# A selective-scan kernel on eight cores: scans and decays eight steps behind the early sums, boundary states of two groups added in one operation, sums ten pairs behind

## The chip, the cores and the metric

The kernel runs on the eight cores of one Trainium2 chip. Every core runs the same program on its own share of the data, and no core waits for another. The metric is the device time of one execution in microseconds, taken from the slowest core. A core has five engines with an instruction queue each, worked off in order: TensorE (PE, with its weight loads as PEld), VectorE (DVE), ScalarE (ACT), GpSimd (POOL) and SyncE (SP, which here issues the DMAs). They meet only at semaphores: an instruction that waits for one holds up all that stands behind it on its engine.

## The reference

For each of 4 batches of 512 positions and 512 channels, a state-space layer runs over a context of 256 features, its result is gated and added to `x`, and a layer norm and a matrix product with ternary weights follow:

```python
x = einsum('ed,bld->bel', in_proj_w, hidden)       # then a causal convolution of 4 taps
u = silu(conv(x) + conv_b)
x_dbl = einsum('ke,bel->bkl', x_proj_w, u)          # dt_lo (16 rows), B (16), C (16)
delta = softplus(dt_proj_w @ dt_lo + dt_proj_b)
# for each channel e and each of 16 states n, over the positions t:
state = state * exp(delta[t] * A[e, n]) + delta[t] * u[t] * B[t, n]
y[t] = sum over n of state * C[t, n]
y = (y + D * u) * silu(layernorm(x))
x = x + y
out = x + layernorm(x) @ ternary(weight).T + bias
```

## The kernel before

A core has one batch and one half of its 512 positions: its own 256, and before them the 256 of the other half (zero for the cores that own the first half). The 512 channels are 4 tiles of 128 (`et` 0 to 3). Each tile has 16 states, so there are 64 **steps** `k` (tile times state). Two steps are a **pair** (32 of them), four are a **group** (16 of them). Below, sum(k) is the early sum of step k, and scan(p), early drive (p) and y_sum(p) belong to pair p.

For the positions before its own half a core needs only the state at the border. The main loop makes it in each step as one sum:
- ACT makes `early_decay` (L456), an exponential of `reach`, the sum of `delta` from a position to the border;
- PE makes `early_drive` of a pair (L626), and may be two pairs ahead of DVE at most;
- DVE multiplies the two and sums them into one column of `start` (`sum_early`, L809).

For the core's own positions:
- POOL makes `drive` of a group (`make_drive`, L325), into a ring of four groups;
- DVE adds the border state to the first column of `drive` (`start_group`, L817);
- ACT makes `decay` (L470), two steps side by side in one bank of PSUM, in a ring of three pairs;
- DVE runs the recurrence of a pair as one scan (L830);
- the scanned states are multiplied by `c_rows` ("weighted"): by POOL a group at a time (`weight`, L339), for every fourth group (3, 7, 11, 15) by DVE a pair at a time (L843);
- PE adds the 16 states of a tile up in `y_sum` (`sum_states`, L647), behind a first product for `D * u` (`add_skip`, L634).

When `y_sum` of a tile is complete, DVE multiplies it by the gate (`take_y`, L856), POOL (tiles 0 and 1, L347) or DVE (tiles 2 and 3, L851) adds it to the transposed rows `x1T` (`add_residual`), and PE feeds `x1T` into the last matrix product (`feed`, L667) and transposes it back for the layer norm (`turn_x1`, L675). `y_sum` is one bank: `add_skip` of a tile waits until `take_y` of the tile before it is done.

The order on each engine is written out by hand, as numbers at the head of the file:
- Scans and decays stand four steps behind the early sums (`SCAN_LAG`, `DECAY_LAG`), and the sums on PE eight pairs behind the early drives (`SUM_LAG`); `SUMS_AT` replaces this for the last pairs.
- POOL makes `drive` of a group, then weights the group three before it (`WEIGHT_LAG`); `RESIDUAL_AT` says behind which group its two `add_residual` stand.
- `FEED_AT = (27, 31)`: behind the early drives of pair 27 and pair 31 PE feeds tile 0 and tile 1, and waits there for POOL's `add_residual` of that tile.
- Inside a tile the work for the next one is strewn in by state number: ACT makes its exponential and logarithm at states 6 and 7, DVE its `delta`, `du` and `reach` at states 7 to 9, ACT copies `own_delta` at state 11, behind DVE's `reach`.

In the first tile ACT also copies blocks of transposed weights (`ternary`, L493) that PE has turned (L659, L662); `copy_ternary(2)` stands just ahead of `early_decay` of step 8. In the second tile ACT makes the gate's sigmoid in four stages at steps 19, 21, 23 and 26.

Of the kernel before, what the change touches and what calls it, by code (L numbers as in the profile page):

```python
# [22 lines left out]
ALU = mybir.AluOpType  # L23
# [7 lines left out]
ET = DI // P  # L31
# [5 lines left out]
GN = 4  # L37
NP, NG = DS // PN, DS // GN
STEPS, PAIRS, GROUPS = ET * DS, ET * NP, ET * NG
# [2 lines left out]
DECAY_RING = 3  # L42
DRIVE_RING = 4
WEIGHTED_RING = 5
DECAY_LAG = 4
SCAN_LAG = 4
SUM_LAG = 8
WEIGHT_LAG = 3
DVE_GROUPS = (3, 7, 11, 15)
SPLIT_GROUP = GROUPS - 2  # L50
SUMS_AT = {28: (20, 21), 29: (22, 23), 30: (), 31: (24,), 32: (25,), 33: (26, 27)}
FEED_LATE_AT = 33
RESIDUAL_AT = (9, 13)
ROWS_ORDER = (("b", 0), ("b", 1), ("c", 0), ("b", 2), ("b", 3), ("c", 1), ("c", 2), ("c", 3))
RSTD_AT = 3
POOL_GATE_AT = (8, 10)
# [10 lines left out]


ACT_SLOT = {"exponent": 6, "logarithm": 7, "own_delta": 11, "copy_duT": 14}
DVE_SLOT = {"log_max": 7, "delta": 8, "du": 9, "reach": 9, "take_y": 14, "last_take_y": 12}  # L70

ACT_FIRST = {"own_delta": 1, "seed": 2, "ternary": {3: 1, 7: 2, 11: 3}}
SIGMOID_AT = (19, 21, 23, 26)
# [17 lines left out]
def build(nc, w_and_ctx_h, small_h, w_dt_h, w_ffn, rows, xT, b_ff, out):  # L91
    with ExitStack() as ctx:
        def sb(name, shape):
            return ctx.enter_context(nc.sbuf_tensor(name, shape, F32))

        def ps(name, shape):
            return ctx.enter_context(nc.psum_tensor(name, shape, F32))

        def sem(name):
            return ctx.enter_context(nc.semaphore(name))  # L100
# [49 lines left out]
        du = sb("du", [P, 2, L])  # L150
        duT = sb("duT", [P, 2, CH, P])
        reach = sb("reach", [P, 2, BEFORE])
# [4 lines left out]
        drive = sb("drive", [P, DRIVE_RING, GN, OWN])  # L157
# [22 lines left out]
        start = ps("start", [P, BANK])  # L180
# [58 lines left out]
        s_start = sem("s_start")  # L239
        s_drive = sem("s_drive")  # L240
        s_started = sem("s_started")
# [9 lines left out]
        s_x1T_late = sem("s_x1T_late")  # L251
# [24 lines left out]
        def place(k):  # L276

            return k // DS, k % DS, k // PN, k // GN
# [29 lines left out]
        def _(pool):  # L308
# [33 lines left out]
            def add_residual(et):  # L342

                pool.wait_ge(s_y, et + 1)
                if et == 0:
                    pool.wait_ge(ld_xT, 16)
                pool.tensor_tensor(x1T[:, et, :], x1T[:, et, :], y[:, et, :], ALU.add).then_inc(s_x1T, 1)  # L347
# [36 lines left out]
            for group in range(GROUPS + WEIGHT_LAG):  # L384
# [6 lines left out]
                if group >= WEIGHT_LAG:  # L391
                    weight(group - WEIGHT_LAG)
                if group in RESIDUAL_AT:
                    add_residual(RESIDUAL_AT.index(group))

# [6 lines left out]
        def _(act):  # L402
# [139 lines left out]

            for k in range(STEPS + DECAY_LAG):
                et, n, _, _ = place(k)
                if k < STEPS:
                    make_early_decay(k)
                if k >= DECAY_LAG:
                    make_decay(k - DECAY_LAG)
                if et + 1 < ET:
# [28 lines left out]
        def _(pe):  # L578
# [87 lines left out]
            def feed(t, e):  # L666
                pe.matmul(fed_banks[t], x1T[:, e, t * P:(t + 1) * P], ternary[:, e, :], start=(e == 0), stop=False)  # L667
# [5 lines left out]
            def turn_x1(t, e):  # L673
                bank = x1_banks[t][:, e * P:(e + 1) * P] if e < ET - 1 else y_sum[:, t * P:(t + 1) * P]
                last = pe.transpose(bank, x1T[:, e, t * P:(t + 1) * P], ident)  # L675
                if e == ET - 2:
                    last.then_inc(s_x1_turned, 1)
                if e == ET - 1:
                    last.then_inc(s_x1, 1)
# [23 lines left out]

            for pair in range(max(SUMS_AT) + 1):
                et, p = pair // NP, pair % NP
                if pair < PAIRS:
                    make_early_drive(pair)
                if et + 1 < ET:
                    if p == PE_SLOT["project_dt"]:
                        project_dt(et + 1)  # L710
                    if p == PE_SLOT["turn_du"]:
                        turn_du(et + 1)
                if et == 0 and p in PE_FIRST["ternary"]:
                    turn_ternary(*PE_FIRST["ternary"][p])
                for e, at in enumerate(FEED_AT):
                    if pair == at:
                        if e == 0:
                            pe.wait_ge(s_duT, ET)
                        pe.wait_ge(s_x1T, e + 1)
                        feed(0, e)  # L720
                if pair == SUM_LAG:
                    pe.wait_ge(s_ternary_copied, ET)
                    pe.wait_ge(s_diag_d, ET)
                if pair == FEED_LATE_AT:
                    pe.wait_ge(s_x1T_late, 1)
                    feed(0, ET - 2)
                for summed in SUMS_AT.get(pair, (pair - SUM_LAG,) if pair >= SUM_LAG else ()):
                    sum_states(summed)

            pe.wait_ge(s_started, GROUPS)  # L730
            for t in range(TT):
                for e in range(ET - 1):
                    turn_x1(t, e)
            feed(1, 0)
            for pair in range(SUMS_AT[max(SUMS_AT)][-1] + 1, PAIRS):
                sum_states(pair)
            feed(1, 1)
            pe.wait_ge(s_x1T_late, 2)
# [7 lines left out]
        def _(dve):  # L746
# [62 lines left out]
                dve.scalar_tensor_tensor(faded, faded, 1.0, driven, ALU.mult, ALU.mult,  # L809
                                         accum_out=start[:, k:k + 1]).then_inc(s_start, 1)  # L810

            def start_group(group):

                dve.wait_ge(s_start, GN * (group + 1))
                dve.wait_ge(s_drive, group + 1)
                first = drive[:, group % DRIVE_RING, :, 0]
                dve.tensor_tensor(first, start[:, GN * group:GN * (group + 1)], first, ALU.add).then_inc(s_started, 1)  # L817

            def scan(pair):
                group = pair // PG  # L820
                j = pair % PG * PN
                dve.wait_ge(s_decay, pair + 1)
                if pair % PG == 0:
                    dve.wait_ge(s_started, group + 1)
                state = decay[:, pair % DECAY_RING, :]
                if group not in DVE_GROUPS:
                    if group >= WEIGHTED_RING:
                        dve.wait_ge(s_summed, PG * (group - WEIGHTED_RING + 1))
                    state = weighted[:, group % WEIGHTED_RING, j:j + PN, :].rearrange("p n t -> p (n t)")
                dve.tensor_tensor_scan(state, decay[:, pair % DECAY_RING, :],  # L830
                                       drive[:, group % DRIVE_RING, j:j + PN, :].rearrange("p n t -> p (n t)"), 0.0,
                                       ALU.mult, ALU.add).then_inc(s_scan, 1)
# [14 lines left out]
            def add_residual(et):  # L847

                dve.wait_ge(s_y, et + 1)
                dve.wait_ge(ld_xT, 16)  # L850
                dve.tensor_tensor(x1T[:, et, :], x1T[:, et, :], y[:, et, :], ALU.add).then_inc(s_x1T_late, 1)  # L851

            def take_y(et):
                dve.wait_ge(s_summed, NP * (et + 1))
                dve.wait_ge(s_gate, et // 2 + 1)
                dve.tensor_tensor(y[:, et, :], y_sum[:, 0:OWN], gate[:, et, BEFORE:], ALU.mult).then_inc(s_y, 1)  # L856
# [44 lines left out]

            for k in range(STEPS + SCAN_LAG + 1):
                et, n, _, _ = place(k)
                if k < STEPS:
                    sum_early(k)
                if k >= SCAN_LAG and k - SCAN_LAG < STEPS:
                    lagged = k - SCAN_LAG
                    if lagged % GN == 0:
                        start_group(lagged // GN)
                    if lagged % PN == PN - 1:  # L910
                        scan(lagged // PN)
                if k > SCAN_LAG and (k - SCAN_LAG) % PN == 0:
                    pair = (k - SCAN_LAG) // PN - 1
                    if pair // PG in DVE_GROUPS:
                        weight(pair)
                if et + 1 < ET:
                    if n == DVE_SLOT["log_max"]:
                        log_max(et + 1)
                    if n == DVE_SLOT["delta"]:
                        round_off(et + 1)  # L920
                        make_delta(et + 1)
                    if n == DVE_SLOT["du"]:
                        make_du(et + 1)
                    if n == DVE_SLOT["reach"]:
                        make_reach(et + 1)
                if et == 0 and n == DVE_FIRST["diagonal"]:
                    dve.wait_ge(s_b_copied, 1)
                    dve.wait_ge(s_mask, 1)
                    diagonal(NG - 1)
                if et > 0 and k < STEPS and n == DVE_SLOT["take_y" if et < ET - 1 else "last_take_y"]:  # L930
                    take_y(et - 1)
                    if et == ET - 1:
                        add_residual(et - 1)

            for t in range(TT):
                dve.wait_ge(s_x1_turned, TT)
# [67 lines left out]
```

## Time and profile before

| | us |
|---|---|
| median of three runs | 124.01 (123.91 to 124.73) |
| the profiled execution | 123.91 |
| its span on the slowest core (core 3) | 122.1 |
| spans of the eight cores | 119.9 to 122.1 |
| PE busy in the span | 100.6 (82%) |
| DVE busy | 103.0 (84%) |
| ACT busy | 85.1 (70%) |
| POOL busy | 82.2 (67%) |

The span runs from the first to the last instruction of the core; the profiled execution is 1.8 us longer than the span. Busy shares are means over stages with different limits, so the views by time count for more: before 31 us the kernel loads, projects and convolves; from 31 to 114 us the main loop runs; behind that stand the last tile's gate, the layer norm's statistics and the output.

### The profile page before, as it was taken

To read this page: it belongs to the slowest core of one execution; us is meant where nothing else is said; L and a number is where in the kernel's file an instruction comes from. 1 tells how busy PE (TensorE), PEld (TensorE's weight loads), DVE (VectorE), ACT (ScalarE), POOL (GpSimd) and SP (SyncE) were. 2 spreads that over 40 slices of the span, in tenths; PEclk is the share of its full clock that TensorE was granted. 3 is DMA by queue.
4 is the path that set the end of the run, shared out by engine and by line. 5 is a ranking of instruction groups with operands and counts; after the bars stand their busy time and mean duration, and the time that the engine had idled before them with its cause. 6 is when DMAs were issued, how large, how long until landed. Compare 5 with 4: busy or idle time off the path is not lost. (4 is left out here: it accounts for less than half of the span.)

```text
span 122.1 us, 1578 instructions; the slowest of 8 cores (119.9 to 122.1 us)
## 1 busy us (share of the span) xinstructions
PE 100.6 (82%) x436; PEld 71.5 (59%) x436; DVE 103.0 (84%) x266; ACT 85.1 (70%) x197; POOL 82.2 (67%) x55
## 2 busy tenths in 40 slices
PE   6759988895999745997826999966899999999880
PEld 6314532494787534855524585844678788777530
DVE  2027981999969999995799999999999999999881
ACT  4024649995899769999997999961999897021110
POOL 0044000099592899999999999998999985565300
PEclk9999999999999999999999999999999999999999
DMA  3933892019989993000000000000000000000004
GB/s 99 198 126 62 250 281 94 11 21 146 309 118 251 404 255 139 0 0 5 0 0 0 0 3 0 0 3 0 0 0 3 5 0 0 3 0 0 0 0 172
DMA packets 3947, 9.03 MB, mean 74 GB/s; under 512 B 305, under 2 KB 1233, under 8 KB 3938
## 3 DMA queue, kind: packets, MB, share of 16 engines
q1 hardware_dynamic: 3938, 8.93, 27.6%
q8 instruction: 3, 0.05, 0.2%
q14 instruction: 6, 0.05, 0.1%
HBM read 8.37 MB, written 0.56 MB: 73 GB/s over the span
## 5 line engine op out<-in xcount | busy, mean ns | idle before, releaser
L626 PE MATMUL early_drive<-diag_b,duT 128*128 128x256 f32 x128 | 33.5, 388 | 10.7 <-DVE early_decay L809 8.6
L325 POOL TENSOR_TENSOR drive<-du,b_rows 128x1024 f32<-128x1024 f32 x16 | 38.2, 2397 | 4.3 <-DMA b_rows<-bc_scratch 3.8
L626 PEld LDWEIGHTS early_drive<-diag_b,duT 128*128 128x128 f32 x128 | 23.1, 190 | 17.0 <-DVE early_decay L809 10.1
L470 ACT ACTIVATE decay<-own_delta,a_pos 128x256 f32<-128x256 f32 x64 | 29.6, 465 | 4.6 <-DVE weighted L830 4.0
L647 PE MATMUL y_sum<-weighted,small 128*128 128x256 f32 x128 | 32.0, 381 | 0.7 <-POOL weighted L339 0.7
L456 ACT ACTIVATE early_decay<-reach,a_pos 128x256 f32<-128x256 f32 x64 | 31.8, 499 | 0.0
L339 POOL TENSOR_TENSOR weighted<-weighted,c_rows 128x1024 f32<-128x1024 f32 (+1 forms) x13 | 28.4, 2188 | 4.1 <-DVE weighted L830 4.1
L830 DVE TENSOR_TENSOR_SCAN weighted<-decay,drive 128x512 f32<-128x512 f32 x24 | 29.2, 1217 | 0.0
L647 PEld LDWEIGHTS y_sum<-weighted,small 128*128 128x128 f32 x128 | 23.9, 190 | 6.9 <-issue 2.2
L809 DVE SCALAR_TENSOR_TENSOR early_decay<-early_decay,early_drive 128x256 f32<-128x256 f32 x64 | 25.7, 412 | 2.3 <-ACT early_decay L456 2.1
L753 DVE SCALAR_TENSOR_TENSOR conv<-decay,small,conv 128x511 f32<-128x511 f32 (+2 forms) x9 | 6.6, 747 | 7.4 <-ACT conv L408 7.2
L830 DVE TENSOR_TENSOR_SCAN decay<-decay,drive 128x512 f32<-128x512 f32 x8 | 9.8, 1225 | 0.1
L379 POOL TENSOR_SCALAR neg_mean_w<-row_sum 128x4 f32<-128x4 f32 x1 | 0.2, 223 | 13.4 <-DVE abs_w L891 13.4
L809 DVE DVE_READ_ACCUMULATOR early_decay<-early_decay,early_drive 128x1 f32 x64 | 8.9, 139 | 0.0
L408 ACT ACTIVATE conv<-decay,small 128x512 f32<-128x512 f32 x3 | 2.3, 778 | 8.3 <-PE decay L590 8.3
L590 PE MATMUL decay<-w_and_ctx 128*128 128x512 f32 x12 | 6.0, 622 | 2.2 <-DMA w_and_ctx<-in_w_and_ctx 2.2
L441 ACT ACTIVATE own_delta<-proj 128x255 f32<-128x255 f32 x4 | 1.5, 383 | 7.0 <-DVE reach L798 6.3
L311 POOL TENSOR_TENSOR diag_b<-masked_ident,b_turned 128x1024 f32<-128x1024 f32 x3 | 5.6, 1896 | 0.4 <-ACT b_turned L532 0.4
L843 DVE TENSOR_TENSOR weighted<-decay,c_rows 128x512 f32<-128x512 f32 x8 | 5.6, 699 | 0.1
L375 POOL TENSOR_SCALAR masked_ident<-small 128x128 f32<-128x128 f32 x1 | 0.6, 611 | 7.3 <-DMA small<-in_small 7.3
L590 PEld LDWEIGHTS decay<-w_and_ctx 128*128 128x128 f32 x12 | 2.1, 193 | 5.6 <-DMA w_and_ctx<-in_w_and_ctx 4.2
L690 PE MATMUL proj<-u,small 128*48 128x512 f32 x8 | 4.2, 611 | 0.9 <-ACT u L413 0.8
(110 smaller groups left out, 145.7 us busy)
## 6 DMA issues: line engine op xcount, KB each, us to landing
b_rows<-bc_scratch SPq DMA_DIRECT2D x4, 512.0 KB, 10.7
c_rows<-bc_scratch SPq DMA_DIRECT2D x4, 512.0 KB, 14.8
w_ff<-in_w_ffn SPq DMA_DIRECT2D x1, 1024.0 KB, 8.3
gate<-in_rows SPq DMA_DIRECT2D x1, 1024.0 KB, 10.6
w_and_ctx<-in_w_and_ctx SPq DMA_DIRECT2D x2, 320.0 KB, 4.5
x1T<-in_xT SPq DMA_DIRECT2D x1, 512.0 KB, 18.0
out<-x1b SPq DMA_DIRECT2D x2, 256.0 KB, 2.1
w_and_ctx<-in_w_and_ctx SPq DMA_DIRECT2D x1, 384.0 KB, 6.5
```

The source lines that it names most:

```text
L311: pool.tensor_tensor(diag_b[:, g], masked_ident[:].unsqueeze(1).unsqueeze(1).broadcast_to([P, CH, GN, P]), b_turned[:, :, g * GN:(g + 1) * ...
L325: pool.tensor_tensor(drive[:, group % DRIVE_RING], du[:, et % 2, BEFORE:].unsqueeze(1).broadcast_to([P, GN, OWN]), b_rows[:, g * GN:(g + 1 ...
L339: pool.tensor_tensor(slot, slot, c_rows[:, g * GN + first:g * GN + last, :], ALU.mult).then_inc(s_pool_weighted, 1)
L456: act.activation(early_decay[:, k % EARLY_RING, :], reach[:, et % 2, :], ACT.Exp, scale=a_pos[:, et, n:n + 1]).then_inc(s_early_decay, 1)
L470: last = act.activation(decay[:, pair % DECAY_RING, half:half + OWN], own_delta[:, et % 2, :], ACT.Exp, scale=a_pos[:, et, n:n + 1])
L590: last = pe.matmul(in_banks[e], w_in[e][:, k, :], cT[:, k, :], start=(k == 0), stop=(k == KM - 1))
L626: last = pe.matmul(early_drive[:, pair % 2, c * PN * P:(c + 1) * PN * P], duT[:, et % 2, c, :], diag_b[:, g, c, j:j + PN, :].rearrange("p ...
L647: last = pe.matmul(y_sum[:, 0:OWN], ident, weighted[:, group % WEIGHTED_RING, pair % PG * PN + i, :], start=False, stop=(p == NP - 1 and i ...
L753: dve.scalar_tensor_tensor(conv[:, e, k:], in_banks[e][:, 0:L - k], taps[:, e, DC - 1 - k:DC - k], conv[:, e, k:], ALU.mult, ALU.add).then ...
L809: dve.scalar_tensor_tensor(faded, faded, 1.0, driven, ALU.mult, ALU.mult, accum_out=start[:, k:k + 1]).then_inc(s_start, 1)
L830: dve.tensor_tensor_scan(state, decay[:, pair % DECAY_RING, :], drive[:, group % DRIVE_RING, j:j + PN, :].rearrange("p n t -> p (n t)"), 0 ...
L843: dve.tensor_tensor(weighted[:, group % WEIGHTED_RING, j:j + PN, :], decay[:, pair % DECAY_RING, :].rearrange("p (n t) -> p n t", n=PN), c ...
```

## The change

Scans and decays go from four to eight steps behind the early sums, and the sums on PE from eight to ten pairs behind the early drives. The border states of two groups are added to `drive` in one operation of 128 x 8 elements, so there are 8 such operations where there were 16. `take_y` of the first three tiles moves from steps 30, 46 and 60 to steps 34, 50 and 64. POOL's `add_residual` of tiles 0 and 1 moves from behind groups 9 and 13 to behind groups 11 and 15. The sums of the last tile come after the loop of early drives, and the feed of tile 2 behind the transposes. No DMA and nothing on SP is moved, and the arithmetic is the same.

```diff
-DECAY_LAG = 4
-SCAN_LAG = 4
-SUM_LAG = 8
+DECAY_LAG = 8
+SCAN_LAG = 8
+START_GROUPS = 2
+SUM_LAG = 10
...
-SUMS_AT = {28: (20, 21), 29: (22, 23), 30: (), 31: (24,), 32: (25,), 33: (26, 27)}
-FEED_LATE_AT = 33
-RESIDUAL_AT = (9, 13)
+SUMS_AT = {30: (20, 21), 31: (22, 23)}
+TAKE_Y_AT = (34, 50, 64)
+RESIDUAL_AT = (11, 15)
...
-                if pair == FEED_LATE_AT:
-                    pe.wait_ge(s_x1T_late, 1)
-                    feed(0, ET - 2)
...
-            pe.wait_ge(s_started, GROUPS)
+            for pair in range(PAIRS - NP, PAIRS - NP // 2):
+                sum_states(pair)
+            pe.wait_ge(s_x1T_late, 1)
+            pe.wait_ge(s_started, GROUPS // START_GROUPS)
             for t in range(TT):
                 for e in range(ET - 1):
                     turn_x1(t, e)
+            feed(0, ET - 2)
             feed(1, 0)
-            for pair in range(SUMS_AT[max(SUMS_AT)][-1] + 1, PAIRS):
+            for pair in range(PAIRS - NP // 2, PAIRS):
                 sum_states(pair)
...
-            def start_group(group):
+            def start_groups(first):
...
-                dve.wait_ge(s_start, GN * (group + 1))
-                dve.wait_ge(s_drive, group + 1)
-                first = drive[:, group % DRIVE_RING, :, 0]
-                dve.tensor_tensor(first, start[:, GN * group:GN * (group + 1)], first, ALU.add).then_inc(s_started, 1)
+                groups = slice(first, first + START_GROUPS)
+                dve.wait_ge(s_start, GN * groups.stop)
+                dve.wait_ge(s_drive, groups.stop)
+                slot = first % DRIVE_RING
+                column = drive[:, slot:slot + START_GROUPS, :, 0]
+                begun = start[:, GN * groups.start:GN * groups.stop].rearrange("p (g n) -> p g n", g=START_GROUPS)
+                dve.tensor_tensor(column, begun, column, ALU.add).then_inc(s_started, 1)
...
-                    if lagged % GN == 0:
-                        start_group(lagged // GN)
+                    if lagged % (GN * START_GROUPS) == 0:
+                        start_groups(lagged // GN)
...
-                if et > 0 and k < STEPS and n == DVE_SLOT["take_y" if et < ET - 1 else "last_take_y"]:
-                    take_y(et - 1)
-                    if et == ET - 1:
-                        add_residual(et - 1)
+                if k in TAKE_Y_AT:
+                    taken = TAKE_Y_AT.index(k)
+                    take_y(taken)
+                    if taken == ET - 2:
+                        add_residual(taken)
```

At the loop's opening this is DVE's queue of before, from the border state of group 0 on. The rows with `start` are early sums, those with `weighted<-decay,drive` scans, and `du` and `reach` belong to the next tile:

```order
L817 TENSOR_TENSOR drive<-start,drive 128x4
L809 SCALAR_TENSOR_TENSOR early_decay,start<-early_decay,early_drive 128x256
L830 SCALAR_TENSOR_TENSOR weighted<-decay,drive 128x512
L809 SCALAR_TENSOR_TENSOR early_decay,start<-early_decay,early_drive 128x256 x2
L830 SCALAR_TENSOR_TENSOR weighted<-decay,drive 128x512
L766 SCALAR_TENSOR_TENSOR proj<-proj,ln_e 128x512
L809 SCALAR_TENSOR_TENSOR early_decay,start<-early_decay,early_drive 128x256
...
L830 SCALAR_TENSOR_TENSOR weighted<-decay,drive 128x512
L791 SCALAR_TENSOR_TENSOR du<-proj,u 128x512
L798 SCALAR_TENSOR_TENSOR reach<-ones,proj 128x256
```

And this is the changed kernel's, from the early sums ahead of it to the same `reach`:

```order
L811 SCALAR_TENSOR_TENSOR early_decay,start<-early_decay,early_drive 128x256 x6
L768 SCALAR_TENSOR_TENSOR proj<-proj,ln_e 128x512
L811 SCALAR_TENSOR_TENSOR early_decay,start<-early_decay,early_drive 128x256
L822 TENSOR_TENSOR drive<-start,drive 128x8
...
L835 SCALAR_TENSOR_TENSOR weighted<-decay,drive 128x512
L793 SCALAR_TENSOR_TENSOR du<-proj,u 128x512
L800 SCALAR_TENSOR_TENSOR reach<-ones,proj 128x256
```

Ahead of `reach` there stood three scans and two border operations, and now one of each; two scans have moved behind it.

At the end of the loop this is PE's queue of before, from the early drives of pairs 30 and 31 on (`proj<-ternary,x1T` and `early_drive<-ternary,x1T` are feeds):

```order
L626 MATMUL early_drive<-diag_b,duT 128x256 x4
L667 MATMUL proj<-ternary,x1T 128x512
L634 MATMUL y_sum<-u,diag_d 128x256
L647 MATMUL y_sum<-weighted,small 128x256 x4
L667 MATMUL proj<-ternary,x1T 128x512
L647 MATMUL y_sum<-weighted,small 128x256 x4
L675 MATMUL early_drive<-small,x1T 128x128 x3
L675 MATMUL start<-small,x1T 128x128 x3
L667 MATMUL early_drive<-ternary,x1T 128x512
L647 MATMUL y_sum<-weighted,small 128x256 x8
```

And this is the changed kernel's, from the early drive of pair 31 on:

```order
L627 MATMUL early_drive<-diag_b,duT 128x256 x2
L668 MATMUL proj<-ternary,x1T 128x512
L648 MATMUL y_sum<-weighted,small 128x256 x4
L635 MATMUL y_sum<-u,diag_d 128x256
L648 MATMUL y_sum<-weighted,small 128x256 x8
L676 MATMUL early_drive<-small,x1T 128x128 x3
L676 MATMUL start<-small,x1T 128x128 x3
L668 MATMUL proj<-ternary,x1T 128x512
L668 MATMUL early_drive<-ternary,x1T 128x512
L648 MATMUL y_sum<-weighted,small 128x256 x8
```

The sums of pairs 22 and 23, which close tile 2, stood ahead of the feed of tile 1 (the first `proj<-ternary,x1T`), and now stand behind it. From `add_skip` of the last tile (`u,diag_d`) to the last sum both have the same operations.

This is POOL's queue of before in the last tile, from `drive` of group 13 on:

```order
L325 TENSOR_TENSOR drive<-du,b_rows 128x1024 [waits s_scan]
L339 TENSOR_TENSOR weighted<-weighted,c_rows 128x1024 [waits s_scan]
L347 TENSOR_TENSOR x1T<-x1T,y 128x256 [waits s_y]
L325 TENSOR_TENSOR drive<-du,b_rows 128x1024 [waits s_scan] x2
L339 TENSOR_TENSOR weighted<-weighted,c_rows 128x1024 [waits s_scan] x2
```

And this is the changed kernel's:

```order
L326 TENSOR_TENSOR drive<-du,b_rows 128x1024 [waits s_scan]
L340 TENSOR_TENSOR weighted<-weighted,c_rows 128x1024 [waits s_scan]
L326 TENSOR_TENSOR drive<-du,b_rows 128x1024 [waits s_scan] x2
L340 TENSOR_TENSOR weighted<-weighted,c_rows 128x1024 [waits s_scan]
L348 TENSOR_TENSOR x1T<-x1T,y 128x256 [waits s_y]
L340 TENSOR_TENSOR weighted<-weighted,c_rows 128x1024 [waits s_scan]
```

`add_residual` of tile 1 has moved behind `drive` of groups 14 and 15 and the weighting of group 12.

## Rows read from the trace of the kernel before

**Rows 1.** The page, busy time, share of the span and instructions of each engine.
```profile
PE 100.6 (82%) x436; PEld 71.5 (59%) x436; DVE 103.0 (84%) x266; ACT 85.1 (70%) x197; POOL 82.2 (67%) x55
```

**Rows 2.** Busy time by stretch: stretch, length, then PE, PEld, DVE, ACT, POOL.
```profile
70.00:80.00 10.00, 10.00 (x43) 7.93 (x44) 10.00 (x28) 9.70 (x24) 10.00 (x7) 1.00 0.00 1
90.00:100.00 10.00, 10.00 (x46) 8.41 (x45) 10.00 (x29) 9.44 (x24) 9.69 (x6) 1.00 0.01 2
```

**Rows 3.** Chain of work that ended last: start, length, work.
```profile
89.01 0.33 DVE y L856
...
89.38 0.70 PE y_sum L634 x2
...
111.00 3.47 PE y_sum L647 x16
...
114.49 0.44 DVE y L856
```

**Rows 4.** ACT in order of time from 33 us: start, duration, work.
```profile
33.20 0.46 ACT L470 ACTIVATE decay<-own_delta,a_pos 128x256 f32<-128x256 f32 x1
...
38.18 0.57 ACT L493 ACTIVATE ternary<-y_sum 128x512 f32<-128x512 f32 x1
38.66 0.50 ACT L456 ACTIVATE early_decay<-reach,a_pos 128x256 f32<-128x256 f32 x1
...
43.74 0.38 ACT L441 ACTIVATE own_delta<-proj 128x255 f32<-128x255 f32 x1 [1.82 <-DVE reach L798]
```

**Rows 5.** PE in order of time, the last turning of ternary block 2.
```profile
36.60 0.39 PE L662 MATMUL y_sum<-small,neg_mean_w 128*128 128x128 f32 x2
```

**Rows 6.** DVE in order of time, 34 to 87 us; brackets: idle before, releaser.
```profile
34.95 0.17 DVE L817 TENSOR_TENSOR drive<-start,drive 128x4 f32<-128x4 f32 x1 [1.13 <-POOL drive L325]
...
39.19 0.42 DVE L809 SCALAR_TENSOR_TENSOR early_decay<-early_decay,early_drive 128x256 f32<-128x256 f32 x1
...
43.62 0.39 DVE L809 SCALAR_TENSOR_TENSOR early_decay<-early_decay,early_drive 128x256 f32<-128x256 f32 x1
...
45.46 0.39 DVE L809 SCALAR_TENSOR_TENSOR early_decay<-early_decay,early_drive 128x256 f32<-128x256 f32 x1
...
47.34 0.40 DVE L809 SCALAR_TENSOR_TENSOR early_decay<-early_decay,early_drive 128x256 f32<-128x256 f32 x1
...
54.07 0.68 DVE L843 TENSOR_TENSOR weighted<-decay,c_rows 128x512 f32<-128x512 f32 x1
...
58.13 0.42 DVE L809 SCALAR_TENSOR_TENSOR early_decay<-early_decay,early_drive 128x256 f32<-128x256 f32 x1 [1.45 <-ACT early_decay L456]
...
60.92 0.42 DVE L809 SCALAR_TENSOR_TENSOR early_decay<-early_decay,early_drive 128x256 f32<-128x256 f32 x1 [0.61 <-ACT early_decay L456]
...
86.68 0.39 DVE L809 SCALAR_TENSOR_TENSOR early_decay<-early_decay,early_drive 128x256 f32<-128x256 f32 x1
```

**Rows 7.** POOL in order of time, 57 to 106 us.
```profile
57.60 4.66 POOL L325 TENSOR_TENSOR drive<-du,b_rows 128x1024 f32<-128x1024 f32 x2
62.23 2.35 POOL L339 TENSOR_TENSOR weighted<-weighted,c_rows 128x1024 f32<-128x1024 f32 x1
...
81.59 2.34 POOL L339 TENSOR_TENSOR weighted<-weighted,c_rows 128x1024 f32<-128x1024 f32 x1
...
93.79 0.75 POOL L347 TENSOR_TENSOR x1T<-x1T,y 128x256 f32<-128x256 f32 x1
...
99.49 2.36 POOL L339 TENSOR_TENSOR weighted<-weighted,c_rows 128x1024 f32<-128x1024 f32 x1 [0.31 <-DVE weighted L830]
```

**Rows 8.** PE in order of time, from the feed of tile 1 on.
```profile
103.72 1.02 PE L667 MATMUL proj<-ternary,x1T 128*128 128x512 f32 x2
104.58 0.59 PE L634 MATMUL y_sum<-u,diag_d 128*128 128x256 f32 x2
```

**Rows 9.** DVE in order of time, from scan(27) to the last tile's statistics.
```profile
101.90 1.22 DVE L830 TENSOR_TENSOR_SCAN weighted<-decay,drive 128x512 f32<-128x512 f32 x1
...
113.03 0.68 DVE L940 BATCH_NORM_STATS2 x_stats<-early_drive 128x6 f32<-128x128 f32 x3
```

More of the change, by code:

```diff
@@ L69 @@
 ACT_SLOT = {"exponent": 6, "logarithm": 7, "own_delta": 11, "copy_duT": 14}
-DVE_SLOT = {"log_max": 7, "delta": 8, "du": 9, "reach": 9, "take_y": 14, "last_take_y": 12}
+DVE_SLOT = {"log_max": 7, "delta": 8, "du": 9, "reach": 9}
 ACT_FIRST = {"own_delta": 1, "seed": 2, "ternary": {3: 1, 7: 2, 11: 3}}
@@ L823, in scan @@
                 if pair % PG == 0:
-                    dve.wait_ge(s_started, group + 1)
+                    dve.wait_ge(s_started, group // START_GROUPS + 1)
                 state = decay[:, pair % DECAY_RING, :]
```

## The prediction, made before the changed kernel was run

> **What bounds the kernel now.** The busy shares [rows 1] name no single bound: DVE has 84% of the span and PE 82%. The table by stretch says more [rows 2]: from 70 to 80 us and from 90 to 100 us DVE and PE are busy all of the time, and POOL nearly so. The chain that ended last [rows 3] runs through DVE until `take_y` of tile 1 at 89.01 us, and from 89.38 to the last sum, which ends at 111.00 + 3.47 = 114.47, it is PE's alone. What follows (gate, statistics, output) starts with `take_y` of the last tile at 114.49 and is not touched by the change. So I ask one thing: when does PE end the last sum? Both engines are full, so the change can win only where an engine idles or loses work, and loses wherever it adds a wait. DVE idles little in the loop: 1.13 us for the first `drive` [rows 6], 1.45 and 0.61 us for early decays that ACT brings late [rows 6]; from there on I find it full until 113.03 [rows 9].
>
> **The border operations.** Eight of sixteen go. Two steps with one scan take 45.46 - 43.62 = 1.84 us without a border operation and 47.34 - 45.46 = 1.88 with one [rows 6]: a border operation costs 0.04 us of DVE's time, and eight save 0.3. The one of double width is in no row; it costs between that and the whole duration of a single one, 0.17 us [rows 6], and I take 0.04. The Trainium skill puts the fixed cost of a DVE operation on PSUM at about 125 ns (Perfetto Trace Analysis, Optimizing Scalar/DVE Operations), which would make eight of them 1.0 us; as an estimate from that page, the four that fall away in the stretch counted below would take 0.3 us more off the time that I forecast. The distance of 0.04 us in the rows decides.
>
> **The opening of the loop.** With four decays less ahead of it, ACT reaches early decay 8 sooner, but not by their whole 4 x 0.40 us, since `copy_ternary(2)` stands ahead of it and needs PE's turning, which ended at 36.60 + 0.39 = 36.99 [rows 5]. So that copy goes from 38.18 to about 37.08, and early decay 8 and sum(8) with it by 1.1 us [rows 4, 6]: sum(8) goes from 39.19 to 38.09. From there to sum(10) DVE has the same queue in both kernels (a border operation, `delta`, a sum, a scan, `du`, `reach`), 43.62 - 39.19 = 4.43 us. So `reach` of the next tile is ready 1.1 us earlier, and with it `own_delta`, for which ACT waits there (43.74) [rows 4]. But DVE has done two scans less, 2 x 1.14 = 2.27 us (the 1.84 hold a scan of 1.22 [rows 9] and two sums that last 0.39 and overlap it; a sum is worth 0.31 to 0.39, I take 0.35, which leaves 1.14 for a scan). It has lost 1.2 us in idle time.
>
> From `own_delta` to early decay 24 ACT works without a pause in the trace, for the same operations in both kernels (a step of ACT holds an early decay and a decay, whatever the lag). So sum(24), which waits for that decay, comes 1.1 us earlier too: 60.92 becomes 59.82 [rows 6]. DVE's own weighting of pair 7 (0.68 us [rows 6]) stood inside the stretch in which DVE waits for ACT; it is now at step 24, behind it, so it counts in full. Scan(9) moves to step 27, past the `delta`, `du` and `reach` of tile 2: it ends at 59.82 + 0.68 + 4.43 + 1.84 = 66.8.
>
> **DVE from there to scan(27).** In the trace it takes from 60.92 to 101.90 + 1.22 = 103.12 [rows 6, 9], 42.2 us, all of it work. The changed kernel has in this stretch two scans more (2.27), the weighting of pair 7 (0.68), the sums 60 to 63 (1.4), and four border operations less (-0.16): 59.82 + 42.2 + 4.2 = 106.2 for the end of scan(27), and two double steps before it, 106.2 - 3.7 = 102.5, for scan(25). `take_y` of tile 1 lies in this stretch in both, with four sums and two scans more ahead of it: 89.01 [rows 3] - 1.1 + 0.68 + 1.4 + 2.27 - 0.08 = 92.2.
>
> **POOL.** Its `drive`s of groups 6 and 7 end at 57.60 + 4.66 = 62.2, and the weighting of group 4 begins at 62.23 [rows 7]. It needs scan(9), so it now begins at 66.8, and POOL, which has nothing else in front of it, stands still for 4.5 us. From 62.23 to 81.59 it works on, 19.36 us [rows 7], of which 0.73 is an `add_residual` that moves out: the weighting of group 8 could start at 85.4 and waits for scan(17), about 86.2 (86.68 - 1.1 + 0.68 - 0.08) [rows 6]. Behind it stand, up to the end of `add_residual` of tile 1, eight operations of 2.33 us (half of the 4.66) and two residuals of 0.73: 86.2 + 18.6 + 1.5 = 106.3. Were POOL without this backlog, that residual could still not end before scan(25), the weighting of group 12 (2.36 [rows 7]) and itself (0.75): 102.5 + 3.1 = 105.6. Before, it began at 93.79 [rows 7], and nobody waited.
>
> **PE's end.** From `take_y` of tile 1 (92.6 at its end) PE has `add_skip` and twelve units of 0.865 us (half of the 1.73 that two sums take; 3.47 for four [rows 3]) up to the end of early drive 31: 103.4. Now its queue holds the feed of tile 1, which waits for that residual until 106.3, and behind the feed sums 22 and 23, then `add_skip` of tile 3 and everything else. So: feed 0.86 (103.72 to 104.58 [rows 8]), two sums 1.73 and 0.1 until DVE sees them: 109.0. DVE, done with scan(27) at 106.2, waits there for `take_y` of tile 2, 0.44 us [rows 3]: 109.4. From `add_skip` to the last sum PE has the same operations as before, 114.47 - 104.58 = 9.9 us [rows 3, 8]: 119.3. DVE's own tail hides behind that: 109.4 + 0.75 for the residual (POOL's duration [rows 7]) + 4.6 for four scans + 1.4 for two weightings + at most 1.5 for the statistics (113.03 [rows 9] to 114.49 [rows 3]) = 117.6. The last sum ends 4.85 us later than before. On the profiled execution of 123.91 us, 0.1 under the median of 124.01, that is **128.8 us**; without POOL's backlog 128.1.
>
> **The rivals.** (1) The feed isn't held, and only the moved `take_y` counts. It needs the residual by 104.4, so that the sums end with scan(27); against it stands that scan(25) alone puts it at 105.6. Then `take_y` runs from 106.3 to 106.7, PE's 9.9 us end at 116.7, and the time is 123.91 + 2.2 = 126.1. (2) The kernel gets faster: the longer lead takes DVE's idle time away instead of adding to it. Were all 3.2 us of it gone, scan(27) would end at 103.1 + 1.4 - 0.3 - 3.2 = 101.0, scan(25) at 97.3; the residual at 100.4, the feed, the sums, `take_y` and PE's 9.9 us give 113.5, and the time 122.9. It decides at scan(25): if it ends before 98.3 the change wins, since from its end to the last sum lie 3.1 + 0.86 + 1.83 + 0.44 + 9.9 = 16.1 us. For it speaks that early sums need neither `drive` nor `decay`, so the wait of 1.13 us at 34.95 goes; against it that in the opening PE and ACT feed these sums no faster than the trace shows, and that ACT's unbroken stretch up to early decay 24 is as long as before. (3) Neither: the two make up for each other, within 1%, if the idle time stays as it is and the residual is in time.
>
> **How the numbers follow.** I give the forecast 0.82, with 127.3 to 129.9 as its own range (the end of scan(27) 0.8 us either way, which holds the bounds of a sum's and a border operation's worth; POOL with and without backlog), rival 1 0.08, rival 2 0.05, rival 3 0.05. A measurement of this kernel can tell about 1% (1.2 us) from no change. Slower by over 1% are the forecast and rival 1: 0.90; faster 0.05; the same 0.05. The range goes from 125.8, below rival 1, to 129.9, the forecast with scan(27) 0.8 us later and POOL 0.3 us slower over its last ten operations.
>
> **What would show it.** In the trace of the changed kernel: sum(8) at about 38.1 and `reach` about 1.1 us earlier than before, with two scans less done; DVE idle over 2 us ahead of the sum of step 23; POOL idle for about 4.5 us ahead of the weighting of group 4, and again under 1 us ahead of that of group 8; PE idle for some 3 us ahead of the feed of tile 1, released by POOL; DVE idle for 2.5 to 3 us ahead of `take_y` of tile 2; and from there to the last sum PE without a gap. I am wrong if scan(25) ends before 100 us, if POOL's queue doesn't stand still at group 4, or if PE finds the residual done when it comes to the feed.

## The result, and the profile after

The changed kernel takes 130.66 us (median of 4 runs, 129.99 to 131.62) against 124.37 for the kernel before in the same session: ratio 1.054 (95% interval 1.049 to 1.059). It is slower, by 6.3 us where 4.8 were forecast. The profiled execution took 130.37 us; its slowest core is core 5 with 128.6 us.

The busy shares answer to [rows 1]. DVE has lost share (84% to 80%), since it now stands still in the tail. PE has kept its 82%: it is busy 105.7 us instead of 100.6 with the same 436 products, at a mean granted clock of 0.942 on this core where core 3 of the kernel before had 1.000.

```profile
PE 105.7 (82%) x436; PEld 76.1 (59%) x436; DVE 102.8 (80%) x258; ACT 85.3 (66%) x197; POOL 82.5 (64%) x55
```

DVE of core 5 in order of time (start, duration, work, and in brackets the idle time before it and what ended it): sum(8), sum(24), `take_y` of tile 1, scans 25 and 27, the border operation of double width behind them, `take_y` and the residual of tile 2, `take_y` of tile 3. They answer to [rows 6, 9].

```profile
38.04 0.42 DVE L811 SCALAR_TENSOR_TENSOR early_decay<-early_decay,early_drive 128x256 f32<-128x256 f32 x1 [0.43 <-ACT early_decay L457]
...
59.77 0.42 DVE L811 SCALAR_TENSOR_TENSOR early_decay<-early_decay,early_drive 128x256 f32<-128x256 f32 x1 [0.61 <-ACT early_decay L457]
...
91.87 0.46 DVE L861 TENSOR_TENSOR y<-y_sum,gate 128x256 f32<-128x256 f32 x1
...
101.17 1.22 DVE L835 TENSOR_TENSOR_SCAN weighted<-decay,drive 128x512 f32<-128x512 f32 x1
...
104.84 1.21 DVE L835 TENSOR_TENSOR_SCAN weighted<-decay,drive 128x512 f32<-128x512 f32 x1
...
105.98 0.14 DVE L822 TENSOR_TENSOR drive<-start,drive 128x8 f32<-128x8 f32 x1
110.74 0.42 DVE L861 TENSOR_TENSOR y<-y_sum,gate 128x256 f32<-128x256 f32 x1 [4.62 <-PE y_sum L648]
111.20 0.42 DVE L856 TENSOR_TENSOR x1T<-x1T,y 128x256 f32<-128x256 f32 x1
...
121.24 0.42 DVE L861 TENSOR_TENSOR y<-y_sum,gate 128x256 f32<-128x256 f32 x1 [2.46 <-PE y_sum L648]
```

POOL of the same core, which answers to [rows 7]: the weightings of groups 4 and 8, and the residual of tile 1 behind the weighting of group 12.

```profile
66.77 2.36 POOL L340 TENSOR_TENSOR weighted<-weighted,c_rows 128x1024 f32<-128x1024 f32 x1 [5.74 <-DVE weighted L835]
...
86.16 2.36 POOL L340 TENSOR_TENSOR weighted<-weighted,c_rows 128x1024 f32<-128x1024 f32 x1 [0.68 <-DVE weighted L835]
...
103.09 2.34 POOL L340 TENSOR_TENSOR weighted<-weighted,c_rows 128x1024 f32<-128x1024 f32 x1
105.40 0.71 POOL L348 TENSOR_TENSOR x1T<-x1T,y 128x256 f32<-128x256 f32 x1
```

PE of the same core, which answers to [rows 8]: early drive 31, the feed of tile 1, sums 22 and 23, `add_skip` of tile 3, the last sums.

```profile
102.41 1.03 PE L627 MATMUL early_drive<-diag_b,duT 128*128 128x256 f32 x4
106.16 1.46 PE L668 MATMUL proj<-ternary,x1T 128*128 128x512 f32 x2 [2.73 <-POOL x1T L348]
107.42 3.28 PE L648 MATMUL y_sum<-weighted,small 128*128 128x256 f32 x8
111.22 0.70 PE L635 MATMUL y_sum<-u,diag_d 128*128 128x256 f32 x2 [0.52 <-DVE y L861]
...
117.58 3.62 PE L648 MATMUL y_sum<-weighted,small 128*128 128x256 f32 x16
```

Read the three together. POOL works from 66.77 to the end of the residual at 106.11 with one pause of 0.68 us, and the chain that ended last runs along POOL for all of that stretch, where before it was DVE and then PE [rows 3]. PE comes to the feed at 103.43, stands still for 2.73 us, and then needs 4.58 us (106.16 to 110.74) up to `take_y` of tile 2 for the feed and two sums; the forecast had 2.69 for that. Their products run in part at half pace: the sums take 3.28 us here and 1.89 for as many on core 0, which has the same wait.

```profile
105.21 1.12 PE L668 MATMUL proj<-ternary,x1T 128*128 128x512 f32 x2 [2.75 <-POOL x1T L348]
...
106.17 1.89 PE L648 MATMUL y_sum<-weighted,small 128*128 128x256 f32 x8
...
108.10 0.42 DVE L861 TENSOR_TENSOR y<-y_sum,gate 128x256 f32<-128x256 f32 x1 [2.94 <-PE y_sum L648]
```

The table of the stretch from 106 to 108 us shows why (length, busy time of PE, PEld, DVE, ACT and POOL, then the granted TensorE clock): 1.00, which is 2.4 GHz, on core 0, and a mean of 0.70 on core 5, 0.50 (1.2 GHz) on core 1.

```profile
core 0: us, PE busy (x) PEld busy (x) DVE busy (x) ACT busy (x) POOL busy (x), PEclk, DMA share, GB/s
106.00:108.00 2.00, 2.00 (x9) 1.33 (x7) 0.00 (x0) 0.00 (x1) 1.52 (x1) 1.00 0.00 0
core 1: us, PE busy (x) PEld busy (x) DVE busy (x) ACT busy (x) POOL busy (x), PEclk, DMA share, GB/s
106.00:108.00 2.00, 2.00 (x3) 0.92 (x4) 0.00 (x0) 0.54 (x2) 2.00 (x1) 0.50 0.00 0
...
core 5: us, PE busy (x) PEld busy (x) DVE busy (x) ACT busy (x) POOL busy (x), PEclk, DMA share, GB/s
106.00:108.00 2.00, 1.84 (x4) 0.99 (x5) 0.12 (x2) 0.88 (x2) 1.97 (x2) 0.70 0.00 0
```

All eight cores wait 2.72 to 2.75 us ahead of the feed. On cores 0, 4, 6 and 7 the clock stays at 1.00 and DVE waits 2.92 to 2.94 us for `take_y` of tile 2; on cores 1, 2, 3 and 5 it falls and DVE waits 4.33 to 4.64 us. The Trainium skill describes these two levels of the array's clock as a gate that follows how busy PE has been (TensorE: Matmul & The Clock Gate, Part 1: The HAM clock gate); the trace agrees, with the addition that one and the same wait lowered it on half of the cores.

### The profile page after: what moved, and what is told of

Read it like the earlier page. It is cut to its first block, busy times and chain, and to the rows that moved or that the text cites. A ratio compares the mean times of both kernels' runs of the same rounds, so it can differ in the third digit from the quotient of the medians.

```text
span 128.6 us, 1563 instructions; the slowest of 8 cores (125.9 to 128.6 us)
## 1 busy us (share of the span) xinstructions
PE 105.7 (82%) x436; PEld 76.1 (59%) x436; DVE 102.8 (80%) x258; ACT 85.3 (66%) x197; POOL 82.5 (64%) x55
## 4 chain that ended last, share of the span: by engine, by line
POOL 31%; ACT 20%; PE 18%; DMA 11%; DVE 10%; issue 5%; SPq 1%; DVEq 0%; POOLq 0%
POOL drive L326 14%; POOL weighted L340 11%; PE y_sum L648 8%; DMA w_ff<-in_w_ffn 7%; DMA w_and_ctx<-in_w_and_ctx 5%; ACT early_decay L457 4%; ACT decay L471 3%; PE early_drive L627 3%; POOL diag_b L312 3%; DVE weighted L835 3%; POOL gate L372 2%; ACT abs_w L486 2%; PE proj L668 2%; ACT sign_w L490 2%; ACT gate L501 2%
## 5 line engine op out<-in xcount | busy, mean ns | idle before, releaser
L627 PE MATMUL early_drive<-diag_b,duT 128*128 128x256 f32 x128 | 36.8, 420 | 9.6 <-DVE early_decay L811 7.6
L627 PEld LDWEIGHTS early_drive<-diag_b,duT 128*128 128x128 f32 x128 | 25.5, 208 | 16.0 <-DVE early_decay L811 9.2
L648 PE MATMUL y_sum<-weighted,small 128*128 128x256 f32 x128 | 33.6, 398 | 0.0
L648 PEld LDWEIGHTS y_sum<-weighted,small 128*128 128x128 f32 x128 | 25.8, 202 | 5.4 <-issue 1.7
L861 DVE TENSOR_TENSOR y<-y_sum,gate 128x256 f32<-128x256 f32 x4 | 1.8, 440 | 7.1 <-PE y_sum L648 7.1
L668 PE MATMUL proj<-ternary,x1T 128*128 128x512 f32 x6 | 3.5, 666 | 2.7 <-POOL x1T L348 2.7
```

The costliest lines, as they stand in the source:

```text
L627: last = pe.matmul(early_drive[:, pair % 2, c * PN * P:(c + 1) * PN * P], duT[:, et % 2, c, :], diag_b[:, g, c, j:j + PN, :].rearrange("p ...
L648: last = pe.matmul(y_sum[:, 0:OWN], ident, weighted[:, group % WEIGHTED_RING, pair % PG * PN + i, :], start=False, stop=(p == NP - 1 and i ...
```

## The experiments

The theory: lag 8 delays scan(25) and scan(27) (some 2.2 us); the residual's place behind the weighting of group 12 makes PE wait for POOL (2.7 us); and PE's clock falls behind that wait on some cores (1.4 to 1.7 us). Rivals: the double border operation costs, the clock costs nothing, or step 64 for `take_y` of tile 2 is the loss.

**Only the residual moved back**, run twice, in two sessions.

```
-RESIDUAL_AT = (11, 15)
+RESIDUAL_AT = (11, 13)
```

> The changed kernel, but POOL's add_residual of tile 1 stands behind group 13, as before the change. My theory: the feed of tile 1 finds its rows ready, PE has no gap of 2.7 us there, its clock does not fall behind that gap, and what stays is the late take_y of tile 2 (step 64) and the opening: 126.1 to 126.6 us, 4 to 4.5 us under the changed kernel, 1.4 to 1.8% above the kernel before. The rival (the lag of eight steps costs nearly all, and the held feed only shows a loss that another wait takes over): 129 us or more.

> The changed kernel with the residual of tile 1 back behind the weighting of group 10. Theory: PE doesn't wait ahead of the feed any more, so no clock falls there and take_y of tile 2 stands right behind scan(27): 125.6 to 126.4 us, ratio 1.012 to 1.020, and what is left of the loss is DVE's idle time of some 2.3 us ahead of the sums of steps 18 to 24. Rival (the lag costs PE a wait elsewhere): 128 us or more.

Measured: 125.64 us, ratio 1.012 (1.002 to 1.022), and 126.29 us, ratio 1.020 (1.014 to 1.025). POOL, PE and DVE of the slowest core of the second run:

```profile
99.33 0.73 POOL L348 TENSOR_TENSOR x1T<-x1T,y 128x256 f32<-128x256 f32 x1
...
104.15 1.02 PE L668 MATMUL proj<-ternary,x1T 128*128 128x512 f32 x2
...
106.94 0.42 DVE L861 TENSOR_TENSOR y<-y_sum,gate 128x256 f32<-128x256 f32 x1
107.40 2.26 DVE L856 TENSOR_TENSOR x1T<-x1T,y 128x256 f32<-128x256 f32 x1
```

The residual is done 4 us before PE comes to its feed, no bracket stands at either engine, and `take_y` of tile 2 follows scan(27). So one number of the change is worth 4 to 5 us (126.29 against 130.49, 125.64 against 130.66), and without it about what rival 1 of the prediction forecast (2.2 us for the moved `take_y`) is left: 1.8 us over the kernel before in the first session, 2.5 in the second.

**The wait filled**, to part PE's wait from what its clock does behind it: six products by a column of zeros stand ahead of the feed's wait and add nothing to the sum. The second run stood beside the changed kernel itself, in one session.

```
+            def add_nothing(times):
+                pe.wait_ge(s_zero, 1)
+                for _ in range(times):
+                    pe.matmul(y_sum[:, 0:OWN], zero[:].broadcast_to([P, P]), u[:, 0, BEFORE:], start=False, stop=False)
...
+                        if e == 1:
+                            add_nothing(HOLD_WARM)
                         pe.wait_ge(s_x1T, e + 1)
...
```

> The changed kernel, with six products by zero added on PE ahead of the wait for the feed of tile 1 (2.6 us, into the gap in which PE waits for POOL); they add nothing to the sums. My theory: the granted clock falls because PE stood idle, so with the gap filled no core falls to half clock from 105 to 111 us, the feed and the sums 22 and 23 take 2.7 us on every core and not 4.6, and the time falls by 1.4 to 1.9 us, to 128.5 to 129.3. The rival (the clock falls for a cause outside this gap, and the wait itself sets the end): within 0.5 us of the changed kernel, 130 to 131.

> The changed kernel itself, beside its filled form on the same chip. Theory (part of the loss is PE's clock behind its wait of 2.7 us): on the slowest core the feed and the two sums behind that wait take 4 to 5 us instead of the 2.7 us of full clock, and the time is 1.0 to 1.9 us over that of the filled form. Rival (the slowest cores are late for another reason and the clock costs nothing): the two times agree within 0.5 us.

> The changed kernel with six products by a column of zeros in PE's queue ahead of the feed's wait; they add nothing to the sum. Theory: granted clock 1.00 from 100 to 114 us on every core, 2.94 us of wait ahead of take_y of tile 2, 128.5 to 129.3 us, at least 1.0 us under the changed kernel of the same call. Rival: within 0.5 us of it.

Measured: filled 129.47 us, ratio 1.045 (1.036 to 1.054), in the first session. Side by side: changed kernel 130.49, ratio 1.051 (1.047 to 1.056); filled 129.09, ratio 1.041 (1.037 to 1.045). The slowest core of the filled form:

```profile
103.55 2.75 PE L591 MATMUL y_sum<-u,zero 128*128 128x256 f32 x12
...
106.45 1.13 PE L676 MATMUL proj<-ternary,x1T 128*128 128x512 f32 x2 [0.15 <-POOL x1T L350]
...
107.42 1.89 PE L656 MATMUL y_sum<-weighted,small 128*128 128x256 f32 x8
...
109.34 0.42 DVE L871 TENSOR_TENSOR y<-y_sum,gate 128x256 f32<-128x256 f32 x1 [2.94 <-PE y_sum L656]
```

The feed still starts only when POOL's residual is there, 2.9 us after PE came to that place (103.55 to 106.45), but on all eight cores DVE waits 2.93 to 2.95 us, where in the changed kernel beside it five cores had 4.21 to 5.57. So the clock, and not the work, was worth 1.4 us of the time, and 129.09 is within 0.3 us of the forecast, which had the wait and not the clock.

**The longer lag alone**, with sums, `take_y` and residuals in their old places.

```
-DECAY_LAG = 4
-SCAN_LAG = 4
+DECAY_LAG = 8
+SCAN_LAG = 8
```

> The kernel before, with scans and decays eight steps behind the early sums and nothing else changed: residuals, take_y, the sums on PE and the single border operations stand as before. My theory: DVE ends scan(27) some 3 us later than before, POOL stands still for about 4.5 us ahead of the weighting of group 4, PE then waits for late weightings: 126 to 128 us. The rival (all of the loss comes from where the residual and take_y were put, and the lag is free): 124.0 to 124.6 us.

Measured: 132.38 us, ratio 1.068 (1.058 to 1.078): a miss. The slowest core, from the weighting of group 12 on:

```profile
105.37 2.38 POOL L339 TENSOR_TENSOR weighted<-weighted,c_rows 128x1024 f32<-128x1024 f32 x1
...
106.58 1.45 DVE L851 TENSOR_TENSOR x1T<-x1T,y 128x256 f32<-128x256 f32 x1
...
111.42 4.79 POOL L339 TENSOR_TENSOR weighted<-weighted,c_rows 128x1024 f32<-128x1024 f32 x3 [3.67 <-DVE weighted L830]
...
113.81 3.78 PE L647 MATMUL y_sum<-weighted,small 128*128 128x256 f32 x8 [3.16 <-POOL weighted L339]
```

With `take_y` and DVE's residual of tile 2 at step 60, they stand ahead of scans 26 and 27. POOL can weight group 13 only behind these scans, and PE needs group 13 for sums 26 and 27: it waits 3.16 us and then runs them at half pace (3.78 us for 8 products, 1.89 at full clock).

**Sums and `take_y` of tile 2 earlier**, on top of the residual moved back.

```
-SUMS_AT = {30: (20, 21), 31: (22, 23)}
-TAKE_Y_AT = (34, 50, 64)
+SUMS_AT = {28: (18, 19), 29: (20, 21), 30: (22, 23), 31: ()}
+TAKE_Y_AT = (34, 50, 60)
```

> The changed kernel, with add_residual of tile 1 behind group 13, take_y of tile 2 at step 60, and the sums 18 to 23 one pair earlier on PE, so that they are done by then. What stays of the change is the lag, the opening and the double border operation. My theory: DVE's opening and the residual's wait behind POOL leave 0.8 to 1.4 us: 124.8 to 125.6. The rival (the lag is free, the double border operations gain): 123.7 to 124.2. The other rival (the lag costs nearly all): 127 or more.

Measured: 131.68 us, ratio 1.060 (1.047 to 1.073): a miss, 6 us over the kernel that it was meant to better. The rows of its slowest core tell the same story as those of the lag alone:

```profile
104.62 0.42 DVE L861 TENSOR_TENSOR y<-y_sum,gate 128x256 f32<-128x256 f32 x1 [1.17 <-PE y_sum L648]
105.08 1.62 DVE L856 TENSOR_TENSOR x1T<-x1T,y 128x256 f32<-128x256 f32 x1
...
110.09 4.79 POOL L340 TENSOR_TENSOR weighted<-weighted,c_rows 128x1024 f32<-128x1024 f32 x3 [3.67 <-DVE weighted L835]
...
112.49 3.78 PE L648 MATMUL y_sum<-weighted,small 128*128 128x256 f32 x8 [4.02 <-POOL weighted L340]
```

So step 64 is no loss against step 60: with scans eight steps behind, it is the step behind scan(27), and what the change moves there lets POOL weight group 13 in time.

**Single border operations**: START_GROUPS at 1 in the changed kernel.

> The changed kernel with START_GROUPS at 1 again, so that the boundary states of one group are added at a time. Four operations more before scan(27) ends, 0.04 us each by the two steps of before that were compared: 0.2 us over the changed kernel of the same call. If an operation cost its whole 0.17 us or more: 0.7 us or more over it. Rival (the double operation waits for a drive that the single one would not wait for): under the changed kernel.

Measured: 130.11 us, ratio 1.046 (1.040 to 1.052), beside 1.051 (1.047 to 1.056) for the changed kernel in the same session: no difference that the intervals part, and no sign of 0.7 us more. The double operation is not what costs the 6 us, though the intervals leave room for about 1 us of it.

**The residual's new place without the new lag.**

```
-RESIDUAL_AT = (9, 13)
+RESIDUAL_AT = (9, 15)
```

> The kernel before with one number changed: POOL adds the residual of tile 1 behind the weighting of group 12, as in the changed kernel. With scans four steps behind, that weighting ends at 101.85 us and the residual at 102.6, before PE comes to the feed at 103.72. Theory (the place costs only together with the later scans): no difference, ratio 0.997 to 1.003. Rival (the place costs by itself): 1 us or more slower, with PE waiting for POOL ahead of the feed.

Measured: 123.69 us, ratio 0.999 (0.997 to 1.002). The residual ends 1.2 us before PE's feed:

```profile
101.75 0.73 POOL L347 TENSOR_TENSOR x1T<-x1T,y 128x256 f32<-128x256 f32 x1
...
103.66 1.02 PE L667 MATMUL proj<-ternary,x1T 128*128 128x512 f32 x2
```

So the wait of 2.73 us needs both parts: the place behind group 12, and scans that bring group 12 later (with the lag alone, its weighting ended at 105.37 + 2.38 = 107.75).

**A better tail for the kernel before.** Its PE idles between 80 and 88 us and is then the chain to the end [rows 3]; its DVE stands 1.62 us at the residual of tile 2. The first form moves sums up and that residual to POOL:

```
-SUMS_AT = {28: (20, 21), 29: (22, 23), 30: (), 31: (24,), 32: (25,), 33: (26, 27)}
-RESIDUAL_AT = (9, 13)
+SUMS_AT = {20: (12, 13), 21: (14, 15), 22: (), 23: (16,), 24: (17,), 25: (18,), 26: (19,), 27: (20,), 28: (21, 22), 29: (23,), 30: (),
+           31: (24,), 32: (25,), 33: (26, 27)}
+RESIDUAL_AT = (9, 13, 16)
+TAKE_Y_AT = (30, 43, 59)
...
```

The lines left out take that residual from DVE and put PE's feed of tile 2 behind sums 26 and 27.

> The kernel before with three moves: sums 12 to 23 one pair earlier, into PE's idle time between 80 and 88 us; take_y of tile 1 one step on after the sums that it needs, take_y of tile 2 at step 59; the residual of tile 2 on POOL behind the weighting of group 13, where DVE needed 1.62 us for it, and its feed behind sums 26 and 27. If the tail is bound by PE and DVE alike, as the chain of before says, both end 0.8 to 1.2 us earlier: 122.7 to 123.2 us against 123.9. Rival (PE only moves its idle time): no difference.

Measured: 123.35 us, ratio 0.997 (0.993 to 1.001): a miss, as it is not parted from no change where 0.8 to 1.2 us were forecast. Its trace shows what was left lying: PE, which may be two pairs ahead of DVE at most, is idle for 1.81 us ahead of early drive 23, and no sum could fill that time, because `take_y` of tile 1 came only after it.

```profile
86.23 1.13 PE L628 MATMUL early_drive<-diag_b,duT 128*128 128x256 f32 x4 [1.81 <-DVE early_decay L811]
...
87.17 0.40 DVE L858 TENSOR_TENSOR y<-y_sum,gate 128x256 f32<-128x256 f32 x1
```

The second form takes `take_y` of tiles 1 and 2 two steps earlier, puts sum 16 ahead of early drive 23, and has the residual of tile 2 on POOL ahead of the weighting of group 13; the feed of tile 2 is back ahead of sums 26 and 27:

```
+SUMS_AT = {20: (12, 13), 21: (14, 15), 22: (16,), 23: (17,), 24: (18,), 25: (19,), 26: (), 27: (20, 21), 28: (22, 23), 29: (),
+           30: (24,), 31: (25,), 32: (), 33: (26, 27)}
+RESIDUAL_AT = (9, 13, 15)
+TAKE_Y_AT = (30, 41, 57)
...
-FEED_AT = (27, 31)
+FEED_AT = (26, 31)
...
```

> The kernel before with its tail written anew, further than in the run ahead of it: take_y of tile 1 at step 41 and of tile 2 at step 57, the sums ahead of each moved up into PE's idle time, the first feed at pair 26, the residual of tile 2 on POOL between the weightings of groups 12 and 13. Theory: PE is the bound from about 87 us on and has 1.8 us of idle time ahead of early drive 23 that can be filled, so the last sum ends 0.5 us before that of the run ahead and 1.0 to 1.3 us before that of the kernel before: 122.7 to 123.1 us against 124.1, ratio 0.990. Rival (take_y two steps on delays scan(27) and POOL's weighting of group 13, and PE waits for that instead): ratio 0.997 to 1.003.

Measured: 122.04 us against 123.79, ratio 0.987 (0.982 to 0.992): 1.3% faster than the kernel before. In core 3 of the profiled execution:

```profile
84.09 0.40 DVE L858 TENSOR_TENSOR y<-y_sum,gate 128x256 f32<-128x256 f32 x1
84.54 0.70 PE L636 MATMUL y_sum<-u,diag_d 128*128 128x256 f32 x2 [1.37 <-DVE y L858]
...
100.45 0.39 DVE L858 TENSOR_TENSOR y<-y_sum,gate 128x256 f32<-128x256 f32 x1
...
101.05 0.73 POOL L349 TENSOR_TENSOR x1T<-x1T,y 128x256 f32<-128x256 f32 x1
102.77 4.97 POOL L341 TENSOR_TENSOR weighted<-weighted,c_rows 128x1024 f32<-128x1024 f32 x3 [0.99 <-DVE weighted L832]
```

POOL adds the residual in 0.73 us in time in which it stood still anyway, and PE begins `add_skip` of tile 3 at 100.89 instead of 104.58 [rows 8]. It still has an early drive and a feed behind that, so not all of it is won: `take_y` of the last tile starts at 112.63 where core 3 of the kernel before had 114.49 [rows 3]. Which of the moves won how much was not tried.

## Why the prediction missed, step by step

The direction, the place and the wait were those forecast; the time lies 1.9 us over the 128.8 and 0.8 above the range, because of what the wait did to the products behind it.

- **Opening.** Forecast sum(8) 38.09 and sum(24) 59.82; measured 38.04 and 59.77. The 21.73 us between them are the forecast's; that the times themselves agree to 0.05 us is partly luck, as the eight cores of this execution have sum(8) between 36.77 and 38.42. The idle time of DVE between them came as forecast in sum (2.28 us), but not as one wait of over 2 us ahead of step 23, which was a sign named in the prediction: the five brackets from 52.51 to 59.77 hold 0.34, 0.31, 0.56, 0.46 and 0.61.
- **DVE up to scan(27).** `take_y` of tile 1 forecast at 92.2, measured 91.87; the end of scan(27) 106.2 and 106.05 (104.84 + 1.21).
- **POOL.** Weighting of group 4 forecast at 66.8, of group 8 at 86.2, end of the residual 106.3; measured 66.77, 86.16, 106.11. POOL's idle time ahead of group 4 was 5.74 instead of 4.5, since it came to that wait at 61.03 and not at 62.2; nobody waited for that.
- **PE's wait.** "Some 3 us", released by POOL: 2.73.
- **The step that failed: "So: feed 0.86 (103.72 to 104.58 [rows 8]), two sums 1.73 and 0.1 until DVE sees them: 109.0."** The term was sized by rows of the kernel before in which PE had been busy without a gap [rows 3, 8]. Behind a wait that the same paragraph had forecast, these products ran partly at 1.2 GHz: 4.58 us instead of 2.69, so `take_y` of tile 2 came at 110.74, and DVE waited 4.62 us for it where 2.5 to 3 were forecast. At full clock the same stretch takes 2.89 (105.21 to 108.10 on core 0), so of the 1.89 us the clock is 1.69, and 0.2 is the term itself, taken too short. The range had no term for the clock either.
- **The rest.** From `add_skip` to `take_y` of the last tile: forecast 119.3 + 0.02 - 109.4 = 9.9; measured 121.24 - 111.22 = 10.02. What follows `take_y` of the last tile took 9.13 us (130.37 - 121.24) where the forecast kept the 9.42 of before (123.91 - 114.49): that hid 0.3 us of the miss.

Core 5 without the fall would end 1.69 us earlier, but then core 6 would be the slowest: its clock did not fall, and its span is 127.2 us against 128.6. So the estimate without the fall is 130.37 - 1.4 = 129.0, and the filled form measured 129.09. The shares follow from the ratios 1.020, 1.041 and 1.051: 2.0% (2.5 us) for the lag with `take_y` behind it, 2.1% (2.6) for the wait for the residual, 1.0% (1.3) for the clock behind that wait. The first session puts the first two at 1.2% and 3.3%, so their parting is good to about 1 us. No run keeps the short lag and moves `take_y` of tile 2 alone, so within the first share nothing is parted.

What could have been read beforehand: the profiled core 3 of the kernel before shows the clock at 1.00 throughout, but cores 1, 2, 5 and 7 of the same execution do not. On core 5, behind waits of 1.82 and 0.82 us, an early drive took 2.07 us, and 1.12 later; between 44 and 50 us its granted clock was 0.50.

```profile
42.69 1.55 PE L626 MATMUL early_drive<-diag_b,duT 128*128 128x256 f32 x4 [1.82 <-DVE early_decay L809]
...
45.49 2.07 PE L626 MATMUL early_drive<-diag_b,duT 128*128 128x256 f32 x4 [0.82 <-ACT duT L447]
...
49.92 1.12 PE L626 MATMUL early_drive<-diag_b,duT 128*128 128x256 f32 x4
```

My own expectations of two experiments, the lag alone and the earlier sums, failed by 4 and 6 us over their ranges by one omission: I gave too small a price, or none, to the scans queued behind `take_y` of tile 2, which feed POOL's weighting of group 13.

## What to carry to other kernels

A forecast that puts a wait of 2 to 3 us into PE's queue on the critical path must price the matmuls behind it at either clock, by rows of any core in which it fell, and take the slowest core; if the wait can't be removed, products that add nothing can hold the clock. A step moved past others is judged by everyone fed by what now stands behind it: one residual two groups later, harmless alone, cost 4 to 5 us together with later scans. Where the last engine of the chain idles just before its unbroken stretch, its work can be moved up into that time: together with a residual moved from DVE to POOL this shortened the kernel before by 1.3%.

## What the runs showed of the hardware

- The same wait of PE (2.7 us) lowered the granted clock on 4 of 8 cores in one execution and on 5 in another, and left it at 1.00 on the rest; no row here tells beforehand which.
- DVE's `add_residual` of tile 2 took 0.42 us with POOL idle, and 1.62, 1.45, 1.62 and 2.26 beside a weighting on POOL (kernel before, the lag alone, earlier sums, residual moved back). In each of the four it ended 0.28 us after POOL's operation: 104.20 + 1.62 = 105.82 against 103.19 + 2.35 = 105.54 in the kernel before. The Trainium skill says that a DVE operation with two inputs in SBUF and a GpSimd operation that reads SBUF exclude each other for their whole duration (SBUF — State Buffer, Who interferes with whom). The four adds agree: `x1T` and `y` both lie in SBUF. DVE's own weightings agree too, from the other side: one of their two inputs, `decay`, lies in PSUM, and one from 73.42 to 74.14 beside POOL's weighting from 72.72 to 75.07 (kernel before) took 0.72 us, where 0.69 is usual.
- The border operation of double width, 128x8, takes 0.20 to 0.22 us where something follows at once, and the next operation starts 0.07 to 0.08 behind its start, as with 128x4: for so small an operation the width cost nothing.
